# Turning x of every second chunk of the last batch with VectorE blocks and DMAs instead of TensorE and ScalarE

### What is the reference?

```python
pat_k = pattern @ Wk.T + bk
qry = einsum('bnld,ed->bnle', gn(x), Wq) + bq
weight = softmax(einsum('kd,bnld->bnlk', pat_k, qry) / sqrt(128), axis=3)
out = x + einsum('bnlk,kd->bnld', weight, pattern)
```

### Which lines change?

In the last batch, chunks 3, 5, ... 49 (24 of 50, 72 steps) are no longer turned by TensorE and evicted by ScalarE. Five chunks ahead, VectorE transposes each of the three groups of such a chunk (128 x 384) in blocks of 32 x 32 into a staging buffer in the slab, which is free then, with an element step of 9 f32 in what it writes. Seven chunks ahead in the order of stores, the sync engine waits for the staging and issues 16 DMAs from SBUF to SBUF that put the blocks at their partitions (32 rows of 1152 bytes each). `logits` reads these chunks' x as the stationary operand straight from the moved buffer, with a step of 9 f32 between columns. Rings and banks of the turned x are counted over the chunks that TensorE still turns.

```diff
--- before.py
+++ after.py
@@ -1,4 +1,5 @@
 from contextlib import ExitStack
+import itertools
 
 import concourse.bass as bass
 from concourse import mybir
@@ -39,6 +40,14 @@
 SUM_AT, MEAN_AT, SQUARES_AT, MOMENTS_AT, SCALE_AT = 137, 139, 142, 144, 147
 POOL_VARIANCES_AT, POOL_SQUARES_AT, POOL_RSTD_AT = 133, 136, 141
 NORM_PE, NORM_DVE, NORM_POOL = 3, 9, 4
+
+
+BLOCK = 32
+BLOCKS = P // BLOCK
+BLOCK_TURNED = tuple(range(3, CHUNKS, 2))
+BLOCK_LEAD = 5
+MOVE_LEAD = 7
+STAGES, COLS = 2, 3
 
 
 def program(nc, x, pattern, Wq, bq, Wk, bk, out):
@@ -122,6 +131,10 @@
         scaled = sem("scaled")
         added = sem("added")
 
+
+        staged = sem("staged")
+        x_moved = [sem(f"x_moved{i}") for i in range(COLS)]
+
         x_loaded = [sem(f"x_loaded{i}") for i in range(XBUFS)]
         out_stored = [sem(f"out_stored{i}") for i in range(STORES)]
         slab_loaded = [sem(f"slab_loaded{i}") for i in range(SLAB_BUFS)]
@@ -155,6 +168,25 @@
             b, k = divmod(g, STEPS)
             cols = slice(k % GROUP_CHUNK * TILES * C, (k % GROUP_CHUNK + 1) * TILES * C)
             return chunk_place(b, k // GROUP_CHUNK)[:, cols]
+
+        def block_turned(g):
+
+            b, k = divmod(g, STEPS)
+            a = k // GROUP_CHUNK
+            return BLOCK_TURNED.index(a) if b == B - 1 and a in BLOCK_TURNED else None
+
+
+        turned = [g for g in range(G) if block_turned(g) is None]
+        place = {g: e for e, g in enumerate(turned)}
+
+        def stage_of(n):
+            return slab[:, 0, n % STAGES, :]
+
+        def cols_of(n):
+            return slab[:, 1, n % COLS, :]
+
+        def moved(eng, n):
+            eng.wait_ge(x_moved[n % COLS], 16 * BLOCKS * BLOCKS * (n // COLS + 1))
 
         def tile(ap, buf, t, width=P, step=P):
             return ap[:, buf, t * step:t * step + width]
@@ -212,11 +244,25 @@
                     wait_pair(b + 1, (j - SLAB_BUFS) // 2)
                 load_piece(to, j % SLABS, i)
 
+            def move_blocks(n):
+
+                sp.wait_ge(staged, n + 1)
+                if n >= COLS:
+                    wait_group(sp, logits_ready, (B - 1) * STEPS + (BLOCK_TURNED[n - COLS] + 1) * GROUP_CHUNK - 1)
+                width = CHUNK_T * BLOCK
+                for i, j in itertools.product(range(BLOCKS), range(BLOCKS)):
+                    sp.dma_start(cols_of(n)[i * BLOCK:(i + 1) * BLOCK, j * width:(j + 1) * width],
+                                 stage_of(n)[j * BLOCK:(j + 1) * BLOCK, i * width:(i + 1) * width]
+                                 ).then_inc(x_moved[n % COLS], 16)
+
             for w in range(B * CHUNKS):
                 b, a = divmod(w, CHUNKS)
                 wait_stored(w)
                 refill(w)
                 load_ahead(b, a)
+                ahead = w + MOVE_LEAD - (B - 1) * CHUNKS
+                if ahead in BLOCK_TURNED:
+                    move_blocks(BLOCK_TURNED.index(ahead))
 
         @block.gpsimd
         def _(pool):
@@ -268,9 +314,11 @@
                 act.dma_start(dst, src).then_inc(consts_loaded, 16)
 
             def evacuate_x(g):
-                wait_group(act, logits_ready, g - RING)
-                act.wait_ge(x_turned, g + 1)
-                act.activation(xT_sb[:, g % RING, :], xT_ps[:, g % BANKS, 0:TILES * P],
+                e = place[g]
+                if e >= RING:
+                    wait_group(act, logits_ready, turned[e - RING])
+                act.wait_ge(x_turned, e + 1)
+                act.activation(xT_sb[:, e % RING, :], xT_ps[:, e % BANKS, 0:TILES * P],
                                ACT.Copy).then_inc(x_cols, 1)
 
             def scale(g):
@@ -294,7 +342,7 @@
                               chunk_place(b, a)).then_inc(out_stored[w % STORES], 16)
 
             for s in range(G + STORE_LAG):
-                if s < G:
+                if s in place:
                     evacuate_x(s)
                 if s >= STORE_LAG and (s - STORE_LAG) % GROUP_CHUNK == GROUP_CHUNK - 1:
                     store((s - STORE_LAG) // GROUP_CHUNK)
@@ -386,6 +434,22 @@
                 dve.wait_ge(mixed, g + 1)
                 sums = mix_ps[:, g % BANKS, 0:TILES * W1].rearrange("p (t c) -> p t c", t=TILES)[:, :, C]
                 dve.reciprocal(rsum[:, g % RING, :], sums).then_inc(recips, 1)
+
+            def turn_blocks(n, i):
+
+                a = BLOCK_TURNED[n]
+                if i == 0:
+                    if a >= HELD:
+                        r = (B - 1) * AGAIN + a - HELD
+                        dve.wait_ge(x_loaded[r % XBUFS], (r // XBUFS + 1) * 16)
+                    if n >= STAGES:
+                        moved(dve, n - STAGES)
+                to = stage_of(n).rearrange("p (i c t) -> p t i c", i=BLOCKS, c=BLOCK)
+                done = dve.transpose(to[:, i * TILES:(i + 1) * TILES],
+                                     group_columns((B - 1) * STEPS + a * GROUP_CHUNK + i).rearrange(
+                                         "p (t i c) -> p t i c", t=TILES, c=BLOCK))
+                if i == GROUP_CHUNK - 1:
+                    done.then_inc(staged, 1)
 
             def stats_due(b, k):
 
@@ -421,6 +485,10 @@
                     reciprocal(g - RECIP_LAG)
                 for p, group in due[1:]:
                     pair_stats(b + 1, p, group)
+                ahead = g + BLOCK_LEAD * GROUP_CHUNK
+                n = block_turned(ahead) if ahead < G else None
+                if n is not None:
+                    turn_blocks(n, ahead % GROUP_CHUNK)
                 if b + 1 < B:
                     if k == SUM_AT:
                         sum_of_means(b + 1)
@@ -472,10 +540,12 @@
                 if a >= HELD and k % GROUP_CHUNK == 0:
                     r = b * AGAIN + a - HELD
                     pe.wait_ge(x_loaded[r % XBUFS], (r // XBUFS + 1) * 16)
-                wait_group(pe, x_cols, g - BANKS)
+                e = place[g]
+                if e >= BANKS:
+                    pe.wait_ge(x_cols, e - BANKS + 1)
                 x_now = group_columns(g)
                 for t in range(TILES):
-                    last = pe.transpose(tile(xT_ps, g % BANKS, t), x_now[:, t * C:(t + 1) * C], ident[:, :])
+                    last = pe.transpose(tile(xT_ps, e % BANKS, t), x_now[:, t * C:(t + 1) * C], ident[:, :])
                 last.then_inc(x_turned, 1)
 
             def logits(g):
@@ -490,9 +560,16 @@
                         moment_products(b + 1)
                 if k == 0 and b > 0:
                     bias_product(b)
-                pe.wait_ge(x_cols, g + 1)
+                n = block_turned(g)
+                if n is None:
+                    pe.wait_ge(x_cols, place[g] + 1)
+                    cols = [tile(xT_sb, place[g] % RING, t) for t in range(TILES)]
+                else:
+                    moved(pe, n)
+                    by_tile = cols_of(n).rearrange("p (c t) -> p t c", t=CHUNK_T)
+                    cols = [by_tile[:, g % GROUP_CHUNK * TILES + t] for t in range(TILES)]
                 for t in range(TILES):
-                    last = pe.matmul(tile(logit_ps, g % BANKS, t), tile(xT_sb, g % RING, t), M_sb[:, b % 2, :],
+                    last = pe.matmul(tile(logit_ps, g % BANKS, t), cols[t], M_sb[:, b % 2, :],
                                      start=True, stop=True)
                 last.then_inc(logits_ready, 1)
 
```

### What did one profiled run look like?

The page is one execution under the profiler, slowest core; times in us unless marked ns, Lnnn a source line. Parts: engine busy times, 40 slices in busy tenths (PEclk is TensorE's granted clock), DMA queues, the critical chain, the costliest instruction groups (busy, mean ns, idle before and its releaser), DMA issues.

```text
span 2512.5 us, 72695 instructions
## 1 busy us (share of the span) xinstructions
PE 2410.4 (96%) x21672; PEld 2407.3 (96%) x21672; DVE 2223.6 (88%) x10958; ACT 2086.8 (83%) x6001; POOL 1227.1 (49%) x1241
## 2 busy tenths in 40 slices
PE   0499999999999999999999999999999999999998
PEld 0499999999999999999999999999999999999998
DVE  6899998999989998999989999899998999877776
ACT  0288888888888888888888888888888888888887
POOL 0154545545555555455455454554555545545454
PEclk9999999999999999999999999999999999999999
DMA  9868886788868888688876888768886787534563
GB/s 391 340 232 296 307 288 245 252 299 299 295 223 275 296 299 294 214 286 299 296 274 222 302 297 292 258 240 298 305 289 233 265 297 270 199 134 171 190 208 125
DMA packets 162383, 665.52 MB, mean 265 GB/s; under 512 B 18256, under 2 KB 18640, under 8 KB 162000
## 3 DMA queue, kind: packets, MB, share of 16 engines
q1 hardware_dynamic: 103680, 424.72, 49.8%
q10 hardware_dynamic: 58320, 236.15, 24.5%
HBM read 424.87 MB, written 235.93 MB: 263 GB/s over the span
## 4 chain that ended last, share of the span: by engine, by line
PE 95%; DMA 2%; DVE 1%; SPq 1%; issue 0%; ACT 0%; POOLq 0%; POOL 0%; DVEq 0%; ACTq 0%
PE logit_ps L495 32%; PE mix_ps L510 32%; PE turn_ps L503 16%; PE xT_ps L478 16%; DMA slab<-in_x_dram 2%; DVE stats L326 1%; SPq L166 1%; PE logit_ps L459 0%; ACT y_sb L280 0%; PE logit_ps L466 0%; POOLq L62 0%; PE logit_ps L453 0%; POOL x_sb L260 0%; DVE logit_ps L372 0%; DVE shift_sb L379 0%
## 5 line engine op out<-in xcount | busy, mean ns | idle before, releaser
L260 POOL TENSOR_TENSOR x_sb<-x_sb,y_sb 128x384 f32<-128x384 f32 x960 | 962.4, 1003 | 917.0 <-ACT y_sb L280 916.4
L372 DVE CUSTOM_DVE_ANT_0 logit_ps<-logit_ps,bias_sb 128x128 f32<-128x128 f32 x3600 | 953.6, 321 | 216.4 <-PE logit_ps L495 198.7
L280 ACT ACTIVATE y_sb<-mix_ps,rsum 128x128 f32<-128x128 f32 x3600 | 1058.3, 365 | 41.4 <-DVE rsum L388 9.2
L495 PE MATMUL logit_ps<-M_sb,xT_sb 128*128 128x128 f32 x7200 | 1002.8, 275 | 1.8 <-DVE shift_sb L379 1.7
L510 PE MATMUL mix_ps<-pat_aug,prob_sb 128*128 128x129 f32 x7200 | 1001.2, 275 | 0.8 <-ACT prob_sb L287 0.8
L495 PEld LDWEIGHTS logit_ps<-M_sb,xT_sb 128*128 128x128 f32 x7200 | 899.7, 192 | 2.6 <-DVE shift_sb L379 2.2
L510 PEld LDWEIGHTS mix_ps<-pat_aug,prob_sb 128*128 128x128 f32 x7200 | 898.4, 192 | 1.4 <-issue 0.8
L273 ACT ACTIVATE xT_sb<-xT_ps 128x384 f32<-128x384 f32 x1200 | 588.5, 490 | 373.2 <-PE xT_ps L478 351.2
L379 DVE TENSOR_TENSOR shift_sb<-logit_ps,top 128x384 f32<-128x384 f32 x1200 | 656.0, 547 | 28.6 <-DVE top L372 0.9
L326 DVE BATCH_NORM_STATS2 stats<-slab 128x6 f32<-128x360 f32 x1280 | 662.0, 529 | 5.9 <-DMA slab<-in_x_dram 5.9
L287 ACT ACTIVATE prob_sb<-turn_ps 128x384 f32<-128x384 f32 x1200 | 599.7, 500 | 3.2 <-PE turn_ps L503 3.2
(11 more groups left out here) (43 smaller groups left out, 72.4 us busy)
## 6 DMA issues: line engine op xcount, KB each, us to landing
slab<-in_x_dram SPq DMA_DIRECT2D x400, 576.0 KB, 6.5
x_sb<-in_x_dram SPq DMA_DIRECT2D x320, 576.0 KB, 4.9
out_dram<-x_sb ACTq DMA_DIRECT2D x320, 576.0 KB, 4.7
out_dram<-slab ACTq DMA_DIRECT2D x80, 576.0 KB, 3.1
Wk_sb<-in_L_conv_Wk_dram ACTq DMA_DIRECT2D x1, 64.0 KB, 4.3
pat_aug<-in_L_conv_pattern_dram ACTq DMA_DIRECT2D x1, 64.0 KB, 5.5
Wq_sb<-in_L_conv_Wq_dram ACTq DMA_DIRECT2D x1, 64.0 KB, 6.7
bq_sb<-in_L_conv_bq_dram ACTq DMA_DIRECT2D x1, 0.5 KB, 8.6
```

The lines of the kernel that those rows point to most:

```text
L260: pool.tensor_tensor(group_columns(g), group_columns(g), y_sb[:, g % RING, :], ALU.add).then_inc(added, 1)
L280: last = act.activation(tile(y_sb, g % RING, t), tile(mix_ps, g % BANKS, t, C, W1), ACT.Copy, scale=rsum[:, g % RING, t:t + 1])
L372: last = dve.tensor_tensor_reduce(own, own, bias_sb[:, :], 1.0, LOWEST, ALU.add, ALU.max, top[:, g % RING, t:t + 1])
L495: last = pe.matmul(tile(logit_ps, g % BANKS, t), tile(xT_sb, g % RING, t), M_sb[:, b % 2, :], start=True, stop=True)
```

### How long did it take before?

| What | Value |
|---|---|
| Median of 3 runs | 2515.49 us (2514.18 to 2515.91) |
| The profiled execution's own time | 2514.35 us |
| Span of the profile | 2512.5 us |
| TensorE, busy | 2410.4 us (96%) |
| VectorE, busy | 2223.6 us (88%) |
| ScalarE, busy | 2086.8 us (83%) |
| GpSimd, busy | 1227.1 us (49%) |
| TensorE on the chain that ended last | 95% |
| ... of it logits (L495), mix (L510), turned logits (L503), turned x (L478) | 32%, 32%, 16%, 16% |
| DMA, mean | 265 GB/s |

### What was expected?

The prediction took TensorE to bound the last batch. From 2515.5 us it took off 23 for TensorE's freed time and added 1, giving 2493.5, near enough to the 2493 us predicted, with a range of 2489 to 2522.

### What happened to the run time?

Slower: a run takes 1.2% more time than it did.

The kernel became slower: 2546.49 us (median of 4 runs) beside 2515.70 us before, a ratio of 1.0123 with a 95% interval of 1.0106 to 1.0141. The profiled execution has a span of 2544.9 us.

The account below looks back on a forecast made before the run.

Parts of the forecast that it names:

- What TensorE is freed of: TensorE in the last batch: a step without turned x takes 1.67 us for 1.99, freeing 0.32 us in 72 steps, 23 us.
- strongest way to slower: Logits' weight columns 36 bytes apart: six loads double from 0.75 to 1.5 us, kernel 2540 us; slower by over 0.2%: chance 0.24.
- the likelier case: The whole kernel gets faster by over 0.2%, with 2493 us predicted; chance 0.68.
- The price worked out for it: If strided loads set the pace, a block-turned step in the last batch takes about 2.34 us, 0.35 more than now.
- VectorE's transpose: VectorE in even chunks' steps: a transpose takes 0.4 to 0.5 us, giving back about 1 to 3 us.
- The room for it: VectorE in even chunks' steps, which stay at 1.99 us: some 0.4 us free for a transpose.
- The doubt that went with it: VectorE: a transpose with a strided write taking twice the 0.4 us would cancel most of the gain.
- The moves should land in time: Moves of 576 KB per two chunks, at a DMA share of 0.49 and about three chunks of lead, should land in time.

### Why was the prediction wrong?

The forecast was 2493 us (2489 to 2522), faster; the kernel took 2546.49 us, against 2515.70 before. The main cause is the step of 36 bytes between the columns of the logits' stationary operand, the weights that TensorE loads before a matmul: it doubles the weight loads, six of them from 0.75 to 1.51 us, and the loads then set TensorE's pace. A step without turned x takes 2.43 us for the 1.67 us that it takes with packed weights, and more than the 1.99 us of a step with turned x. With the transposes and the moves taken away and only the strided weights left, the kernel took 2547.79 us, as slow as the whole change; with the weights packed as well, 2492.53 us.

- What TensorE is freed of, 0.32 us in each of 72 steps, was right. The kernel without blocks and with packed weights came in 24 us under the kernel before, where 23 us had been worked out from the one step at the kernel's end that has no x to turn.
- The step that failed is that the strided weight loads were left out of the sum. The prediction named them as its strongest way to slower, with six loads at 1.5 us and 2540 us; the trace has 1.51 us. It then went by the likelier case because no row showed a strided load. The missing rows were no sign that it was free: in the trace before, six packed loads took 0.75 us of the 0.83 us in which their matmuls run (the row below), so there was room for a tenth more and not for twice as much. The price worked out for it was 0.09 us a step too low (2.34 us for 2.43), since 1.5 us was put in place of the 0.83 us while the matmuls took 1.59 us.

```profile
2500.89 0.83 PE L495 MATMUL logit_ps<-M_sb,xT_sb 128*128 128x128 f32 x6
```

- The page "SBUF — State Buffer" of the Trainium skill says, in its section "Door 1: The DMA port swizzle (why `[64,N]` ≈ `[32,N]`)", that SBUF has lines of 16 bytes and that full rate needs at least two hits in a line. The weight loads agree: 0.79 us at a step of 8 bytes, 1.12 at 12, 1.48 at 16, 1.41 at 20 and 1.51 at 36. By that rule the change came out slower. The same passage names 4 fp32 as the step that is free; the load of 1.48 us at that step does not bear this out, and the measurement decides.
- VectorE's transpose, taken at 0.4 to 0.5 us without a row, was mis-sized: it took 0.85 us and put VectorE's step at 2.24 us. (The room for it was read a little low, as some 0.4 us; 1.99 - 1.50 is 0.49 us.) The doubt that went with it, that a transpose of twice the 0.4 us would cancel most of the gain, fits what stood behind the weights: with the weights packed and half the moves, 19 of the 24 us were missing. Written in runs of adjacent elements it took 0.55 us, so the strided write made up the rest. In the change itself this cost nothing that shows, because TensorE was slower still and stayed busy.
- "The moves should land in time" was right for the change as timed, and wrong for the sum it served. The amount of data was looked at, not the issuing: the 16 DMAs of 36 KB, which put the blocks at their partitions, held the sync engine for about 11 us of every pair of chunks, and the x loads stand behind them in its list. With packed weights the kernel still took 2528.46 us, slower than before, and VectorE waited 12.5 us for x loads; with half the moves as well it took 2511.29 us and those waits were gone.

So the forecast would have failed without the strided weights too: the gain of 24 us at TensorE was there, but behind it the issuing of the moves held the kernel at 2528 us (2528.39 with shorter transposes too), and with half of them gone 19 us of the gain were still missing. The trace puts these down to VectorE's strided transposes: with short ones TensorE did 357 matmuls for 334 in the 40 us before x loads came late, where the kernel without blocks did 362. No run shows it for the whole batch.

### What carries over to other kernels?

When an operand moves to a new layout, read the step at which each engine now takes it, above all the stationary operand of small matmuls, where the weight load is nearly as long as the matmul that hides it; a step of two f32 was nearly free here, and steps of four, five and nine about doubled the load. Count DMAs by how long the issuing engine is held and by what stands behind them in its list, not by bytes alone. And work out the next limit behind the one that is removed: here TensorE's 13.3 us for a pair of chunks hid a sync engine that needs about as long (11.9 to 14.0 us) and a late VectorE.

### What did the hardware show that was not expected?

- A DMA of 36 KB from SBUF to SBUF held the sync engine for 0.51 us at least and 0.59 us in the median, with 16 moves for a pair of chunks and with 8. A load of x, 576 KB, took 0.33 us to issue in the kernel before and with 8 moves, and 0.58 us in the kernel after, where it stands behind 16 moves. So here the issuing did not grow with the bytes: 576 KB in 16 DMAs made it about 30 times as long as in one (16 x 0.59 = 9.4 us), and 10.4 to 12.9 us were seen for the 16. The two kinds also differ in where the data comes from and in its shape, so the count is not shown to be the only reason.
- The 32 x 32 transpose of 128 x 384 f32 took 0.85 us when it wrote at a step of 36 bytes and 0.55 us when it wrote 32 adjacent elements at a time.
